# Two quantized linears of a decoder layer: scaling by channels moved, operands turned back by PE, filler matmuls in PE's waits

**Profiler page.** One profiled execution on the slowest core, in us unless ns is written; L12 is line 12 of the kernel. 1 busy time (PEld: TensorE's weight loads), 2 busy tenths in 40 slices (PEclk: granted clock), 3 DMA queues, 4 the chain that ended last, 5 costly groups with the idle time before them and its releaser, 6 DMA issues.

```text
span 502.0 us, 9414 instructions; the slowest of 8 cores (497.0 to 502.0 us)
## 1 busy us (share of the span) xinstructions
PE 436.0 (87%) x3278; PEld 305.7 (61%) x3278; DVE 333.7 (66%) x511; ACT 243.0 (48%) x324; POOL 91.1 (18%) x101
## 2 busy tenths in 40 slices
PE   0596899999999954743898999999999999999997
PEld 0454566666665533330697586886868868688683
DVE  2873568888888887787168668485684856848232
ACT  1455645665672331733375456353563635636120
POOL 5335445544542003010800000000000000000000
PEclk9997799999999986575699999999999999999999
DMA  6917565645447861110556846478474783743001
GB/s 177 320 43 178 123 141 124 127 117 164 91 101 203 269 233 42 42 38 7 157 180 194 266 166 220 162 235 264 129 252 129 240 265 127 242 136 127 2 0 43
DMA packets 59775, 76.23 MB, mean 152 GB/s; under 512 B 6544, under 2 KB 43920, under 8 KB 59344
## 3 DMA queue, kind: packets, MB, share of 16 engines
q1 hardware_dynamic: 58576, 75.51, 50.6%
q10 hardware_dynamic: 1152, 0.12, 0.2%
HBM read 70.50 MB, written 0.92 MB: 142 GB/s over the span
## 4 chain that ended last, share of the span: by engine, by line
PE 63%; DVE 14%; issue 8%; ACT 7%; DMA 4%; SPq 1%; DVEq 1%; POOL 0%; ACTq 0%; POOLq 0%
PE ps L1295 18%; PE ps L1296 17%; PE ps L1297 17%; PE ps L1448 3%; DMA spread_c<-in_upT 2%; DMA dtb_bc<-in_dt_bias 2%; PE ps L1527 1%; DVE cacc L890 1%; SPq L482 1%; PE ps L1432 1%; PE ps L1435 1%; DVE win L930 1%; DVE wsc L1125 1%; PE ps L1420 1%; ACT decays L727 1%
## 5 line engine op out<-in xcount | busy, mean ns | idle before, releaser
L1295 PE MATMUL ps<-bT,win 128*128 128x256 bf16 x256 | 70.9, 277 | 1.7 <-DVE cT L1223 1.7
L1295 PE MATMUL ps<-bT,worka 128*128 128x256 bf16 x256 | 69.8, 273 | 1.5 <-DVE gs L1275 1.5
L1296 PE MATMUL ps<-cT,win 128*128 128x256 bf16 x256 | 70.8, 277 | 0.0
L1297 PE MATMUL ps<-bT,win 128*128 128x256 bf16 x256 | 70.8, 277 | 0.0
L1297 PE MATMUL ps<-bT,workb 128*128 128x256 bf16 x256 | 69.8, 273 | 0.0
L1296 PE MATMUL ps<-cT,worka 128*128 128x256 bf16 x256 | 69.8, 273 | 0.0
L1275 DVE TENSOR_TENSOR gs<-cacc,ps 128x512 f32<-128x512 f32 x32 | 21.8, 681 | 61.3 <-ACT cacc L823 61.3
L823 ACT ACTIVATE cacc<-ps 128x512 f32<-128x512 f32 x32 | 18.8, 587 | 68.0 <-PE ps L1297 68.0
L815 ACT ACTIVATE xn<-gs 128x512 bf16<-128x512 f32 x32 | 20.2, 630 | 58.3 <-DVE gs L1275 58.3
L1278 DVE TENSOR_TENSOR spread_c<-gs,xn 128x512 bf16<-128x512 f32 x32 | 22.1, 692 | 26.8 <-ACT xn L815 26.8
L1258 DVE TENSOR_TENSOR workb<-room,worka 128x1024 bf16<-128x1024 f32 x32 | 37.4, 1220 | 2.7 <-ACT worka L651 2.5
(11 more groups left out here) (272 smaller groups left out, 972.1 us busy)
## 6 DMA issues: line engine op xcount, KB each, us to landing
room<-in_downT SPq DMA_DIRECT2D x32, 512.0 KB, 4.6
room<-in_gateT SPq DMA_DIRECT2D x30, 512.0 KB, 4.5
room<-in_upT SPq DMA_DIRECT2D x30, 512.0 KB, 4.9
room<-in_winT SPq DMA_DIRECT2D x4, 1024.0 KB, 17.0
spread_c<-cums SPq DMA_DIRECT2D x16, 256.0 KB, 5.2
room<-decays SPq DMA_DIRECT2D x64, 64.0 KB, 2.8
et<-spread SPq DMA_DIRECT2D x8, 448.0 KB
wst<-in_woutT SPq DMA_DIRECT2D x8, 256.0 KB, 7.3
```

What stands on the lines that cost most here:

```text
L1295: nc.tensor.matmul(dst, wh, mh, start=first, stop=False)
L1296: nc.tensor.matmul(dst, wh, ml, start=False, stop=False)
L1297: return nc.tensor.matmul(dst, wl, mh, start=False, stop=last)
```

**Old kernel.**

| what | value |
|---|---|
| time, median of 3 | 503.88 us (503.26 to 504.89) |
| the profiled execution, its time | 503.54 us |
| its span, slowest core (of 497.0 to 502.0) | 502.0 us |
| PE busy | 436.0 us, 87% |
| VectorE (DVE) busy | 333.7 us, 66% |
| ScalarE (ACT) busy | 243.0 us, 48% |
| GpSimd (POOL) busy | 91.1 us, 18% |
| mean granted TensorE clock, core 1 | 0.935 |

**Computes.**

```python
def _smooth_quant_linear(x, w):              # x: [T, D], w: [O, D]
    amax_x = jnp.max(jnp.abs(x), axis=0)
    amax_w = jnp.max(jnp.abs(w), axis=0)
    s = jnp.sqrt(jnp.maximum(amax_x, EPS) / jnp.maximum(amax_w, EPS))
    s = jnp.maximum(s, EPS)
    xs = x / s
    ws = w * s
    x_scale = jnp.maximum(jnp.max(jnp.abs(xs), axis=-1, keepdims=True), EPS) / QMAX
    w_scale = jnp.maximum(jnp.max(jnp.abs(ws), axis=-1, keepdims=True), EPS) / QMAX
    x_q = jnp.clip(jnp.round(xs / x_scale), -QMAX, QMAX)
    w_q = jnp.clip(jnp.round(ws / w_scale), -QMAX, QMAX)
    return x_q @ w_q.T * x_scale * w_scale.T

def _expert_forward(xe, guw, dw):            # guw: [512, 512], dw: [512, 256], of this sequence
    h = _smooth_quant_linear(xe, guw)
    gate, up = jnp.split(h, 2, axis=-1)
    return _smooth_quant_linear(jax.nn.silu(gate) * up, dw)

x = x + state_space_attention(layernorm(x))
x = x + vmap(_expert_forward)(layernorm(x), fside, ctx)
x = x + eight_experts_with_top_p_router(layernorm(x))
```

**Patch.** The factors are no longer spread. `zn` is scaled where it lies turned, in PSUM, one factor for each partition, by VectorE into SBUF (`zsT`); the turned weights are scaled in place by ScalarE. PE turns both back to rows, fp32, into eight banks of their own. VectorE reduces the rows out of PSUM two tiles at a time, ScalarE scales and rounds out of PSUM, and VectorE subtracts the large number for x and weights alike. The order of the bf16 turns is x, then weights, each with a bank to itself. The loads of the natural weights are gone. `keep_clock(n, bank)` issues n matmuls of 128x512 bf16 on the identity, into a bank that nobody reads: 8 ahead of the first linear, 4 between the first linear's products and the turning of the gated tiles, 6 after it, 3 in the second linear, 16 after it, 4 behind the last turns. Two output tiles of the attention change banks, and PE waits once for the last gate. GpSimd's splits are tied to other semaphores.

```diff
@@ -241,15 +244,15 @@
             return early[m % 2] if m < 4 else slots[m % SLOTS]
 
         def out_bank(tt):
-            return (0, 5, 2, 3)[tt]
+            return tt
 
         def norm_bank(tt):
-            return (4, 6, 7, 1)[tt]
-
-
-        SM_BANK, SR_BANK, WSC_BANK = (0, 1, 2, 5), (3, 4, 6, 6), 7
-        TURN_BANK = {"w": (0, 1, 2, 5), "x": (3, 4, 0, 1)}
-        QM_BANK = (6, 7, 2, 5)
+            return TT + tt
+
+
+        TURN_BANK = {"x": (0, 1, 2, 3), "w": (4, 5, 6, 7)}
+        WSC_BANK = 0
+        QM_BANK = ((4, 5, 6, 7), (2, 3))
 
         sgl = cac
         hf = gs[:].rearrange("p b t -> p (b t)")[:, 0:2 * L].rearrange("p (b t) -> p b t", b=2)
...
@@ -487,16 +492,12 @@
             sp.dma_start(wTr, guwT).then_inc(ld_wT, 16)
             weights(2)
             weights(3)
-            for u in (2 * NX - 2, 2 * NX - 1):
-                sp.wait_ge(placed[u % 3], 64 * (u // 3 + 1))
-            sp.dma_start(wnat, guw).then_inc(ld_wnat, 16)
             sp.wait_ge(und, NX)
             sp.wait_ge(lnd, NX)
             sp.dma_start(w2Tr, dnwT).then_inc(ld_w2T, 16)
             for m in (4, 5, 6, 7, 8, 9):
                 sp.wait_ge(ind, 2 * NX + m // 2 - 4)
                 weights(m)
-            sp.dma_start(w2nat, dnw).then_inc(ld_w2nat, 16)
             for m in range(10, E * PIECES):
                 weights(m)
             for t in range(TH):
...
@@ -761,27 +760,30 @@
                 n = 2 if lin else KD
                 w = IQ if lin else D
                 tiles = TH if lin else TT
-                wn, xv = (w2nat, avs) if lin else (wnat, zn)
+                wT, wq, xq = (w2Tr, wq2, xq2) if lin else (wTr, wTr, zn)
 
                 act.wait_ge(smooth_in, lin + 1)
                 own.link(nc.scalar.activation(sq0[:, 0:n], ra[:, 0:n], ACT.Ln))
                 nc.scalar.activation(sq0[:, 0:n], sq0[:, 0:n], ACT.Exp, scale=0.5).then_inc(smooth_out, 1)
 
-
+                act.wait_ge(sbr, 2 * lin + 1)
+                for k in range(n):
+                    ins = nc.scalar.activation(wT[:, k, :], wT[:, k, :], ACT.Copy, scale=sm[:, k:k + 1])
+                ins.then_inc(wsd, 1)
+
+
+                act.wait_ge(xsi, lin + 1)
+                for t in range(tiles):
+                    nc.scalar.activation(xq[:, t, :], ps[:, t, 0:w], ACT.Copy, bias=MAGIC,
+                                         scale=rx[:, t:t + 1]).then_inc(qa, 1)
                 act.wait_ge(wsi, lin + 1)
                 for t in range(TT):
-                    ins = nc.scalar.activation(wn[:, t, :], wn[:, t, :], ACT.Copy, bias=MAGIC, scale=rw_[:, t:t + 1])
-                own.link(ins)
-                for t in range(TT):
-                    nc.scalar.activation(qw[:, t, 0:w], wn[:, t, :], ACT.Copy, bias=-MAGIC).then_inc(qrw, 1)
+                    nc.scalar.activation(wq[:, t, :], ps[:, TT + t, 0:w], ACT.Copy, bias=MAGIC,
+                                         scale=rw_[:, t:t + 1]).then_inc(qaw, 1)
                 act.wait_ge(wsp, lin + 1)
                 if lin:
                     act.wait_ge(hr, TT)
                 nc.scalar.activation(wscb, ps[:, WSC_BANK, :], ACT.Copy).then_inc(wsb, 1)
-                act.wait_ge(xsi, lin + 1)
-                for t in range(tiles):
-                    nc.scalar.activation(xv[:, t, :], xv[:, t, :], ACT.Copy, bias=MAGIC,
-                                         scale=rx[:, t:t + 1]).then_inc(qa, 1)
                 if lin == 0:
                     nc.scalar.activation(spare[:], ones, ACT.Silu)
                     weight_high(8)
...
@@ -1110,41 +1111,39 @@
                 dve.wait_ge(sbr, 2 * lin + 1)
                 nc.vector.reciprocal(sr[:, 0:n], sm[:, 0:n]).then_inc(sbr, 1)
 
+
                 if lin:
                     own.wait(half_picked)
-                    picked = own.mark(nc.vector.scalar_tensor_tensor(out=avs, in0=av[:, TH:], scalar=which[:, 1:2],
-                                                                     in1=avs, op0=ALU.mult, op1=ALU.add))
-
-                dve.wait_ge((ld_wnat, ld_w2nat)[lin], 16)
+                    link(nc.vector.scalar_tensor_tensor(out=avs, in0=ps[:, TH:TT, 0:IQ], scalar=which[:, 1:2],
+                                                        in1=avs, op0=ALU.mult, op1=ALU.add))
+                dve.wait_ge(sbr, 2 * lin + 2)
                 for k in range(n):
-                    dve.wait_ge(sbp, 2 * KD * lin + k + 1)
                     c = slice(k * P, (k + 1) * P)
-                    ins = nc.vector.tensor_tensor(wn[:, :, c], wn[:, :, c], ps[:, SM_BANK[k], 0:P].unsqueeze(1
-                                                                                  ).to_broadcast([P, TT, P]), ALU.mult)
+                    src, dst = (avs, avs) if lin else (ps[:, TT:], zsT)
+                    ins = nc.vector.tensor_scalar(dst[:, :, c], src[:, :, c], sr[:, k:k + 1], None, ALU.mult)
+                ins.then_inc(xsd, 1)
+
+                def largest_of(dst, bank, t, sem_, m):
+                    dve.wait_ge(sem_, m + t + 2)
+                    return nc.vector.tensor_reduce(dst[:, t:t + 2], ps[:, bank + t:bank + t + 2, 0:w], AX.X, ALU.max,
+                                                   apply_absolute_value=True)
+
+                for t in range(0, tiles, 2):
+                    ins = largest_of(xsc, 0, t, xback, TT * lin)
                 link(ins)
-                link(nc.vector.tensor_reduce(wsc[:], wn[:, :, :], AX.X, ALU.max, apply_absolute_value=True))
-                nc.vector.tensor_scalar(wsc[:], wsc[:], QEPS, 1.0 / QMAX, ALU.max, ALU.mult).then_inc(wsr, 1)
-                dve.wait_ge(wsr, lin + 1)
-                nc.vector.reciprocal(rw_[:], wsc[:]).then_inc(wsi, 1)
-
-                if lin:
-                    own.wait(picked)
-                for k in range(n):
-                    dve.wait_ge(sbp, 2 * KD * lin + n + (KD if k >= 2 else k + 1))
-                    c = slice(k * P, (k + 1) * P)
-                    ins = nc.vector.tensor_tensor(xv[:, :, c], xv[:, :, c], ps[:, SR_BANK[k], k // 3 * P:(k // 3 + 1) * P].unsqueeze(1
-                                                                               ).to_broadcast([P, tiles, P]), ALU.mult)
-                link(ins)
-                link(nc.vector.tensor_reduce(xsc[:, 0:tiles], xv, AX.X, ALU.max, apply_absolute_value=True))
                 link(nc.vector.tensor_scalar(xsc[:, 0:tiles], xsc[:, 0:tiles], QEPS, 1.0 / QMAX, ALU.max, ALU.mult))
                 nc.vector.reciprocal(rx[:, 0:tiles], xsc[:, 0:tiles]).then_inc(xsi, 1)
 
-                def less_magic(t):
-                    dve.wait_ge(qa, TT * lin + t + 1)
-                    nc.vector.tensor_scalar(qx[:, t, 0:w], xv[:, t, :], -MAGIC, None, ALU.add).then_inc(qrx, 1)
-
-                def clamped(g):
-                    what, t = TURNS[lin][g]
+                def less_magic(what, t):
+                    if what == "x":
+                        dve.wait_ge(qa, TT * lin + t + 1)
+                        nc.vector.tensor_scalar(qx[:, t, 0:w], xq[:, t, :], -MAGIC, None, ALU.add).then_inc(qrx, 1)
+                    else:
+                        dve.wait_ge(qaw, TT * lin + t + 1)
+                        nc.vector.tensor_scalar(qw[:, t, 0:w], wq[:, t, :], -MAGIC, None, ALU.add).then_inc(qrw, 1)
+
+                def clamped(what, t):
+                    g = TURNS[lin].index((what, t))
                     dve.wait_ge(qt, len(TURNS[0]) * lin + g + 1)
                     if lin and g == 0:
 
...
@@ -1160,31 +1166,30 @@
 
                 if lin:
                     halves = own.mark(nc.vector.tensor_scalar(acc, xc[:, 0:TH], which[:, 0:1], None, ALU.mult))
-                clamped(0)
-                clamped(1)
+                for t in range(1, tiles):
+                    less_magic("x", t)
+                    clamped("x", t - 1)
+                clamped("x", tiles - 1)
+                less_magic("w", 0)
+                for t in range(1, TT):
+                    less_magic("w", t)
+                    clamped("w", t - 1)
                 if lin:
                     chosen(0)
-                less_magic(0)
-                clamped(2)
-                less_magic(1)
-                clamped(3)
-                for t in range(tiles):
-                    if t + 2 < tiles:
-                        less_magic(t + 2)
-                    clamped(TT + t)
+                clamped("w", TT - 1)
 
                 if lin == 0:
                     def gated_linear(tt):
                         dve.wait_ge(qm, tt + 1)
                         if tt >= 2:
                             dve.wait_ge(ar, tt - 1)
-                        nc.vector.scalar_tensor_tensor(out=hq[:, tt % 2, :], in0=ps[:, QM_BANK[tt], :],
+                        nc.vector.scalar_tensor_tensor(out=hq[:, tt % 2, :], in0=ps[:, QM_BANK[0][tt], :],
                                                        scalar=xsc[:, tt:tt + 1], in1=wscb, op0=ALU.mult,
```

(94 more changed lines are left out.)

**Forecast.** The prediction took a serial chain between VectorE, ScalarE and PE, with no engine full, as the bound; first linear +2, second linear +1 and tail -3 us sum to about 0, giving 503.6 us, range 500.8 to 506.8.

**After the run.** The kernel now needs 0.85% more time.

The changed kernel takes 508.58 us (median of 4; 507.82 to 509.22) against 503.77 us for the kernel before (median of 4, run beside it): 1.0085 of its time, 95% interval 1.0067 to 1.0103. It is slower by 4.8 us.

A forecast was written before the change was run, and what follows sets the result against it.

The forecast's parts named there:

- a slight lean to faster: Whole kernel: faster by over 0.3% had chance 0.36, within 0.3% 0.38, slower by over 0.3% 0.26.
- The dropped loads: Natural weights no longer loaded: frees transfers on which the chain of the linears doesn't wait, taken as 0.
- The tail's gain: Behind the second linear: sixteen filler matmuls bridge PE's pause, so expert start and last turns run faster, -3 us.
- The 4.5 us at half clock: Start of the expert matmuls, 242.3 to about 247 us: the half-clock time shrinks by 2.2 us.
- the sum: All terms: first linear +2, second linear +1, tail -3, unloaded weights 0, about 0 together.
- The first linear: First quantized linear: VectorE gains about 0.9 us, but 32 fp32 transposes and a later first product cost, +2 us.
- The turns' term: First linear: 32 fp32 transposes on PE take 7.8 us, of which VectorE's reductions hide perhaps five.
- the gain: VectorE in the first linear: loses a 2.48 us weight multiply, adds four 0.41 us subtractions, gains about 0.9 us.
- The second linear: Second quantized linear: half the size of the first, taken at +1 us.
- its lean to faster: Fillers between product and turning may also lift the clock in the second linear; no size given.
- The way to a slower kernel: Linears: clock stays low and fillers hold up gated tiles' turning, costing 6 us against the tail's 3: 507 us.

**Why the prediction was wrong.**

Forecast was 503.6 us (500.8 to 506.8), with a slight lean to faster; measured was 508.58 against 503.77 us. The main cause: in the two quantized linears VectorE waits for other engines more than before, for PE above all and once for GpSimd, while the work taken from it saved nothing. In the first linear's stretch to its product VectorE was busy for 15.0 us before and after, and idle for 2.75 us before and 6.14 after (medians of the cores). The linears lost 7.6 us together, and PE's clock in the tail gave 2.2 us back. With GpSimd's overlap, the spreading of the row scales and most of the turns back (24 of 32 in the first linear, 6 of 12 in the second) taken away together, the kernel took 504.84 us, 1.0034 of the kernel before in place of 1.0085: these three hold 3.7 of the 7.6 us, most of it in the second linear (2.8 us). About 3.2 us of the first linear's growth stayed.

- That these linears are a serial chain between VectorE, ScalarE and PE, and that nothing else of the kernel counts, was right. The dropped loads brought nothing that shows: the first linear's factors came at 188.4 us before and 189.2 after, and at 190.0 us in the kernel before with the tail's fillers, whose program is the same up to there, so that is how runs differ.
- The tail's gain was forecast at 3 us: the fillers hold PE's clock over the pause behind the second linear. Right in kind, and a little large. The last turns, at full clock, gave 0.71 us where 0.8 was forecast; the experts gave 1.54 us where 2.2 was. The 4.5 us at half clock that the sum halved were those of the slowest core; the other seven had 3.0 to 3.6 us, and three cores of the changed kernel kept 1.3 to 1.8 us. With every filler left out both came back (3.68 us to the first expert matmul, 259.6 us of experts, 511.36 us in all), and with the tail's 20 fillers alone put into the kernel before it took 501.89 us, 0.9951 of its time.
- The first linear was forecast at +2 us and took +4.0 (26.77 to 30.77 us, from its factors to the second's). The sum had VectorE gain 0.9 us (a multiply of 2.48 us off, four subtractions of 0.41 us on) and 2.8 us of the turns back left uncovered by its reductions. The turns' term was right in size: VectorE waited 2.67 us for them. The step that failed is the gain, and what stood behind the last row scale. VectorE's busy time didn't fall (15.0 us both times), since scaling x out of PSUM took 2.73 us where the multiply had taken 2.48, and the four reductions 4.9 where two had taken 4.6. The last row scale came as late as before (13.63 and 13.47 us behind the factors), and from it to the first product 7.64 us passed in place of 4.28: 1.6 us of it are the four subtractions, and 1.75 us are waits for PE's bf16 turns, which the sum had at nothing. With the weights handled first and x last, and the weights' subtraction back on ScalarE, the first product came 1.2 us sooner. With three quarters of the turns back left out it came 0.8 us sooner. The remaining 0.8 us lie between the product and the second factors, where four fillers stand ahead of the turns of the gated tiles.
- The second linear was forecast at +1 us, as half of the first, and took +3.6 us (20.54 to 24.13). This was the largest miss, and its parts are not halves of anything. GpSimd's split of a weight piece (2.12 us) ran beside VectorE's first scaling of x, which took 1.61 us in place of 0.34; with that split held back the second linear took 22.39 us. The kernel before had a split there too, 2.9 us behind the factors where it is now 2.3, but beside a multiply out of PSUM and a reduction, which it did not hold up: new is what VectorE does beside it. The spreading of the row scales, done before while ScalarE was at work, now stood in PE's queue ahead of the weights' turns and took 2.05 us at half clock; with it left out the second linear took 23.20 us. Neither was in the sum. Both were in the diff: scalings from SBUF to SBUF behind the semaphore that now releases GpSimd, and a changed place in PE's program. With both and half of its turns back left out, its stretch to the product took 12.65 us, against 11.69 before.
- Of the fillers in the linears the prediction said that they help little, and put its lean to faster on those between product and turning. The former is right. Those between product and turning cost instead: without any filler that stretch took 8.95 us in place of 9.83, and the stretches to the products did not change (21.18 and 15.53 us against 21.08 and 15.58).
- The way to a slower kernel that the prediction named, 6 us lost in the linears against the tail's 3, is close to what came, 7.6 against 2.2. Of its reasons, the fillers that hold up the turning of the gated tiles came with 0.9 us; a clock that stays low did not: up to its product the first linear had a granted clock of 0.75, up from 0.60.

What stays open: of the first linear's 4.0 us, order and subtraction hold 1.2 us ahead of the product, the turns back 0.7 when taken away alone, the fillers 0.9; these overlap and were not all taken away in one kernel, and over 1 us of the 4.0 is in none of them. The stretch behind the product moves between 8.4 and 11.1 us from core to core with PE's clock, so differences of some tenths there say little. No run restored the natural weights, so the turns themselves against the loads they replaced were not tried.

**What to carry to other kernels.**

On a chain that passes between engines, time taken off the busiest engine counts only if its next operand is there sooner; go through the waits in order and ask what ends each one, instead of summing the engine's work. A semaphore that releases "off-path" work on GpSimd, and the place of a small matmul in PE's program, belong in the sum as much as the large operations. Filler matmuls pay where PE has nothing to do and a long dense stage follows (about 2 us here for 20 of them), and cost where real work queues behind them.

**What the runs showed of the hardware.**

- Some VectorE operations from SBUF to SBUF stood still while GpSimd ran a tensor operation, for all that was left of it: a 128x256 scaling of 340 ns took 1609 to 1617 ns on all eight cores beside GpSimd's 2.12 us, and a 128x4 operation of 0.17 us took 0.80 us, ending as GpSimd's did (200.44 and 200.42 us). Not all were held: scalings out of PSUM beside the same GpSimd work took 741 to 751 ns each, and in the kernel before a reduction of 128x1024 from SBUF that began beside GpSimd's work took 1.22 us, no more than one of that size without it (1.21 us). The Trainium skill's page "SBUF — State Buffer" (section "SBUF: two separate sides") says that the port pair shared by VectorE and GpSimd is an exclusive lock, held for the whole instruction by whichever started first, and that on VectorE's side operations in a 2-port performance mode or with two SBUF inputs take it. The waits up to GpSimd's end agree with such a lock; in which mode the held operations ran no row tells.
- Behind 4.29 us of filler matmuls PE was idle for 2.91 us and its clock was still 1.00 when the turns came (eight in 1.09 us, against 1.94 us at half clock); it fell at 240.28 us and rose again at 243.70 us, 1.4 us into the experts. The Trainium skill's page "TensorE: Matmul & The Clock Gate" (section "What's actually happening") has the throttled 1.2 GHz as the default that activity releases to 2.4 GHz; the turns at 0.50 without the fillers and at 1.00 with them agree.
- Spreading a 128x4 tile over the partitions by four fp32 matmuls, eight passes on PE, took 2.05 us at half clock and 1.34 us mostly at full clock. The 16 bf16 turns of the weights in the kernel before took 2.15 us: the small spread costs PE as much as turning a whole operand of 512x512.
